# A small vision transformer block on eight cores: class-token work moved from TensorE to VectorE, warm-up products regrouped, causal mask products narrowed

## The chip, the cores and the metric

One Trainium2 chip. The program runs on 8 cores at once; each core handles 4 of the 32 images and shares nothing with the others. The metric is device time in microseconds (us) of the slowest core, from a run without the profiler in the text's table and from one profiled execution where rows of a trace are shown.

## The reference, cut to what matters

```
h   = patches(x) @ W_proj.T + b_proj           # 32 images of 128x128, 16x16 patches -> 64 tokens of 192
h   = concat([cls_tok, h], axis=1)             # one class token ahead: 65 tokens an image
xn  = layernorm(h)
q,k,v = xn @ W_Q + b_Q, xn @ W_K + b_K, xn @ W_V + b_V          # 12 heads of 64
scores = where(causal, q k^T / 8, -1e5);  z = softmax(scores) @ v
h   = h + z @ W_O + b_O
h   = h + ffn(layernorm(h))                    # 8 routed experts (top 2 of 4 groups of 2) + 1 shared, inner width 128
```

The class token is position 0 of each image, and the mask is causal, so it attends only to itself. Its row of the output depends on nothing in the image: `cls_tok`, its layernorm, its value, that value through `W_O`. It is the same for all images and is computed once on every core. The patch tokens do attend to it, so its key is needed too.

## The kernel before, in words

Everything is float32, except the constant products that only keep TensorE busy (`keep_warm`, bfloat16, 128x128 by 128x512) and the mask products. A core has 256 patch tokens (2 tiles of 128 rows, `t` = 0 and 1) and one class column. Eight PSUM banks are placed by hand. Each engine's instructions are in one hand-written order; a semaphore wait holds everything behind it on that engine.

- **Loads.** All are issued by SyncE (SP) in one queue: `crows` (class row, projection bias and output bias, 4 partitions), `first` in three pieces (projection weights with the pixels of tile 0), `pixels1` in two, `wv` in two, `wqk` in four with `small` between, `wo`, `bout`, `wffn` in three, `w2`. The trace calls them by these names.
- **Embedding.** TensorE issues 7 `keep_warm` products, waits for `ones` and `crows`, adds the projection bias to both token banks with a product of one row (`projection_bias`, L294), then for each piece of `first` two products (`embed`, L290), each of them two records in the trace. Two `keep_warm` products (L286) follow pieces 0 and 1, and `class_column` (L299) turns the normalised class row into a column with two products of one row and one column. Then tile 1's six products.
- **First layernorm.** VectorE takes the statistics from PSUM (L757, L759, L761), GpSimd (POOL) does the power -0.5 (L249), VectorE normalises (L765), TensorE turns the tile (`turn`, L304, L305). ScalarE keeps `xv` (the turned tile minus the class column, two parts, L639) and `x1` (L644).
- **Attention.** `values_first` and `values_rest` (L340, L346) make v for a tile. `class_values_first` and `class_values_rest` (L351, L358) make the class token's value as 3 single-column products each, for one half of the heads at a time; VectorE adds the bias (L804). `qk_first` and `qk_rest` (L309, L314, L316) make q and k of one half of the heads. `mask` (L321) writes the causal mask into a score bank by a product of a 128x128 identity with a 128x390 mask, both float32r; `scores` (L332) accumulates on it. There are four score units (tile, half), each of which goes: VectorE `shift` (L781 maximum, L783 difference), ScalarE `exp` (L667), VectorE `sums` (L789, L792) and `probabilities` (L797), TensorE `turn_p` (L374), ScalarE `keep_p` (L671), TensorE `values` (L385), ScalarE and VectorE `keep_z` (L677, L819), TensorE `project` (L394).
- **Class row through the output weights.** `class_rows` (L365) and `class_output` (L370) on TensorE with a copy on ScalarE between (L718); VectorE's `class_output` (L811, L813) adds the result to the rows of h0 and makes `c_h1`; its layernorm ends in the second `class_column`, which stands ahead of the second layernorm's first turn on TensorE, and ScalarE copies it into `x2` (L727).
- **Second layernorm, experts.** `residual` (L824), the same layernorm steps, `keep_x2` (L681), then `hidden_first`, `hidden_rest` (L401, L406), the router's products (L422, L427), silu, product, `down` (L438), and `gather` (L880). The change leaves this stage as it was from `hidden_first` on.

ScalarE's order in attention, which the change touches, is before:

```
            for j in range(HH):
                keep_q(0, j)
            exp(0)
            keep_q(1, 0)
            keep_k(0)
            exp(1)
...
            keep_p(0)
            keep_v(0)
```

## Time and profile before

| | |
|---|---|
| median of 3 runs | 77.89 us (77.80 to 78.63) |
| the profiled execution | 77.92 us |
| its span, slowest core (core 4) | 76.1 us |
| spans of the eight cores | 75.3, 72.8, 75.6, 76.1, 76.1, 75.7, 75.3, 75.7 us |
| busy on core 4: TensorE, VectorE, ScalarE, POOL | 92%, 47%, 26%, 10% |

The profile page and the trace show one execution. "PE" is TensorE's products, "PEld" its weight loads, "DVE" VectorE, "ACT" ScalarE, "SPq" the issuing of transfers on SyncE. L and a number is a line of the kernel before. A float32 product appears as two records. The profiled execution's time is 1.8 us above the span of its slowest core; that part lies outside the span. The chain of waits follows the last instruction back to what released each step, so its pieces add up to the span; a busy duration in a timeline can overlap its neighbour's.

### The profile page before, as it was taken

The numbers are of one execution on the slowest core, as the hardware profiler recorded it, in microseconds if no ns is written. First come the engines' busy times: TensorE is split into PE (matmuls) and PEld (weight loads), VectorE is DVE, ScalarE is ACT, GpSimd is POOL, SyncE is SP. The second block draws the span as 40 slices with busy tenths as digits, with TensorE's granted clock in tenths as the row PEclk, the third lists the DMA queues.
The fourth block names the chain that finished last, engine by engine and source line by source line (L and its number), as shares of the span: only waits on it lengthen the run. The fifth ranks groups of instructions, "written<-read, shape, count | busy, mean of one in ns | idle before, by whom it ended". The sixth has DMA issues, their size and how long they took to land.

```text
span 76.1 us, 1442 instructions; the slowest of 8 cores (72.8 to 76.1 us)
## 1 busy us (share of the span) xinstructions
PE 69.7 (92%) x559; PEld 52.9 (69%) x559; DVE 35.7 (47%) x114; ACT 19.9 (26%) x53; POOL 7.5 (10%) x28
## 2 busy tenths in 40 slices
PE   5999999959999999799989996999979999999950
PEld 2275878937787779487957686599967896967530
DVE  0430303241320606970699966520459891726870
ACT  6000001060400600956093411310850403003100
POOL 2250000237500000000000022110000000000000
DMA  0797899999998000000000000000000000000003
GB/s 4 216 227 184 265 317 263 316 323 331 320 324 322 23 0 0 0 0 0 9 0 0 4 9 0 0 0 0 0 0 0 0 9 0 4 0 0 0 2 103
DMA packets 2902, 6.80 MB, mean 89 GB/s; under 512 B 456, under 2 KB 1484, under 8 KB 2896
## 3 DMA queue, kind: packets, MB, share of 16 engines
q1 hardware_dynamic: 2896, 6.72, 29.4%
q8 instruction: 4, 0.07, 0.4%
q14 instruction: 2, 0.02, 0.1%
HBM read 6.52 MB, written 0.20 MB: 88 GB/s over the span
## 4 chain that ended last, share of the span: by engine, by line
PE 76%; DVE 14%; ACT 3%; issue 3%; POOL 1%
PE bank L401 11%; PE bank L438 9%; PE bank L290 9%; PE bank L286 8%; PE bank L309 7%; PE bank L406 6%; PE bank L340 4%; PE bank L332 2%; DVE s L783 2%; PE bank L346 2%; DVE smax L781 2%; PE bank L294 2%; PE bank L314 2%; PE bank L299 2%; PE bank L394 2%
## 5 line engine op out<-in xcount | busy, mean ns | idle before, releaser
L401 PE MATMUL bank<-x,wffn 128*128 128x257 f32 (+2 forms) x48 | 8.9, 331 | 0.1
L286 PE MATMUL bank<-const-bfloat16-1.0 128*128 128x512 bf16 x17 | 7.5, 556 | 0.8 <-PEq L1026 0.8
L401 PEld LDWEIGHTS bank<-x,wffn 128*128 128x128 f32 x48 | 7.3, 191 | 1.1 <-issue 0.6
L438 PE MATMUL bank<-w,hid 128*128 128x192 f32 x36 | 7.5, 343 | 0.5 <-DVE hid L869 0.5
L438 PEld LDWEIGHTS bank<-w,hid 128*128 128x128 f32 x36 | 5.7, 189 | 2.3 <-issue 1.3
L880 DVE SCALAR_TENSOR_TENSOR acc<-bank,cw,acc 128x192 f32<-128x192 f32 x16 | 5.9, 410 | 1.6 <-PE bank L438 1.6
L688 ACT ACTIVATE silu<-bank 128x257 f32<-128x257 f32 x9 | 3.2, 386 | 10.6 <-PE bank L406 10.5
L869 DVE TENSOR_TENSOR hid<-bank,silu 128x257 f32<-128x257 f32 x9 | 3.8, 419 | 4.6 <-ACT silu L688 4.6
L309 PE MATMUL bank<-x,wqk 128*128 128x260 f32 x24 | 5.8, 391 | 0.0
L406 PE MATMUL bank<-x,wffn 64*128 64x257 f32 (+2 forms) x48 | 5.3, 346 | 0.0
L394 PE MATMUL bank<-wo,z 128*128 128x192 f32 x24 | 4.5, 332 | 0.8 <-DVE z L819 0.8
L309 PEld LDWEIGHTS bank<-x,wqk 128*128 128x128 f32 x24 | 4.4, 190 | 0.9 <-issue 0.3
L290 PE MATMUL bank<-first 128*128 128x192 f32 x12 | 4.8, 554 | 0.0
L394 PEld LDWEIGHTS bank<-wo,z 128*128 128x128 f32 x24 | 3.8, 190 | 1.1 <-ACT z L677 1.1
L406 PEld LDWEIGHTS bank<-x,wffn 64*128 64x128 f32 x48 | 3.6, 186 | 1.4 <-issue 1.2
L290 PEld LDWEIGHTS bank<-first 128*128 128x128 f32 x12 | 3.6, 329 | 0.8 <-issue 0.7
L340 PE MATMUL bank<-wv,xv 128*128 128x384 f32 x8 | 3.1, 505 | 1.2 <-ACT xv L639 0.8
L627 ACT COPY h<-bank 128x192 f32<-128x192 f32 x2 | 0.6, 318 | 13.5 <-DVE stats L757 13.5
L781 DVE TENSOR_REDUCE smax<-bank 128x6 f32<-128x390 f32 x4 | 2.2, 558 | 3.9 <-PE bank L332 3.9
L286 PEld LDWEIGHTS bank<-const-bfloat16-1.0 128*128 128x128 bf16 x17 | 2.1, 130 | 2.5 <-issue 2.5
L651 ACT ACTIVATE q<-bank,small 128x256 f32<-128x256 f32 x6 | 2.7, 473 | 4.4 <-PE bank L314 4.4
L667 ACT ACTIVATE s<-s 128x390 f32<-128x390 f32 x4 | 2.1, 527 | 6.2 <-DVE s L783 6.2
(124 smaller groups left out, 106.4 us busy)
## 6 DMA issues: line engine op xcount, KB each, us to landing
wffn<-w_ffn SPq DMA_DIRECT2D x3, 576.0 KB, 10.3
first<-w_and_x SPq DMA_DIRECT2D x3, 320.0 KB, 5.2
w<-w SPq DMA_DIRECT2D x1, 864.0 KB, 13.4
wqk<-w_qk SPq DMA_DIRECT2D x2, 384.0 KB, 8.6
wo<-w_o SPq DMA_DIRECT2D x1, 576.0 KB, 8.9
pixels<-x SPq DMA_DIRECT2D x2, 192.0 KB, 7.7
wv<-w_v SPq DMA_DIRECT2D x1, 384.0 KB, 8.2
wqk<-w_qk SPq DMA_DIRECT2D x2, 192.0 KB, 8.7
```

The source lines that it names most:

```text
L286: pe.matmul(dst[:], warm, nc.const_aps.tensor(1.0, [P, 512], BF16), start=True, stop=True)
L290: return pe.matmul(token_bank(t)[:, 0:D], pixels[:, c, :], wproj[:, c, :], start=False, stop=(c == KC - 1))
L309: pe.matmul(chunk_bank(half, j, kind)[:, cols], w, x1_flat(0)[:, cols], start=True, stop=False, skip_group_check=True)
L340: pe.matmul(value_bank(t, half)[:, 0:HD // 2], xv[:, 0, ts], wv[:, half * (HD // 2):(half + 1) * (HD // 2)], start=True, stop=False)
L394: mm = pe.matmul(project_bank(t)[:, 0:D], z[:, j, t, :], wo[:, j, :], start=(j == 0), stop=(j == HP - 1))
L401: pe.matmul(hidden_bank(e, n)[:, cols], wffn[:, e, n * P:(n + 1) * P], x2[:, 0, cols], start=True, stop=False, skip_group_check=True)
L406: mm = pe.matmul(hidden_bank(e, n)[:, cols], wffn[rows, e, 2 * P:3 * P], x2[rows, 1, cols], start=False, stop=True, skip_group_check=True)
L438: mm = pe.matmul(y_place(e, t), hid[:, e, t * P:(t + 1) * P], w2[:, e, :], start=True, stop=True)
L688: nc.scalar.activation(silu[:, e % 3, :], hidden_bank(e, 0)[:, 0:TC], ACT.Silu).then_inc(silu_done, 1)
L781: nc.vector.tensor_reduce(smax[:, u, :], unit, AX_X, ALU.max).then_inc(s_max, 1)
L869: nc.vector.tensor_tensor(hid[:, e, :], hidden_bank(e, 1)[:, 0:TC], silu[:, e % 3, :], ALU.mult).then_inc(f_prod, 1)
L880: ins = nc.vector.scalar_tensor_tensor(out=acc[:, t, :], in0=y, scalar=cw[:, t, e:e + 1], in1=acc[:, t, :], op0=ALU.mult, op1=ALU.add)
```

## The change

- TensorE begins with 11 constant products in place of 7, and the two after each of the first two pieces of `first` go. Tile 0's projection bias moves behind its fourth embedding product, tile 1's behind tile 0's sixth; both now wait for a transfer of its own (`bproj`).
- The class row arrives on all 128 partitions with the same row as a column beside it (`crows`, 128 x 194). VectorE normalises both directly. The first `class_column` goes, and with it the twelve single-column value products of each half's pair of functions. The class token's value is made by VectorE with six `tensor_tensor_reduce` instructions on 128 x 192 float32 with `wv_t`, a turned copy of the value weights (576 KB more to load, ahead of `wo`).
- `bproj` and `crows` are issued by ScalarE.
- The mask is made of two bfloat16 products per unit, each 64x64 by 64x390 on its own half of rows and columns, at the start of `scores(u)`.
- `values_first(0)` waits for one part of `xv` instead of two. `class_rows` moves ahead of `values_rest(1)`; `class_output` ahead of `values(1)`.
- ScalarE does `keep_q(1, 0)` and `keep_k(0)` ahead of `exp(0)`, `keep_q(1, 1)` and `keep_k(1)` ahead of `exp(1)`, its class copy after `keep_p(0)`, and `keep_x2(0)` ahead of the class column's copy.
- The second class column moves behind `turn(turned_2(0), ...)`, with one `keep_warm` product after it in place of two. The sum `c_base` of VectorE moves from the start into `class_output`.

```diff
         causal = sb("causal", [P, NK])
-        ident_r = sb("ident_r", [P, P], F32R)
-        causal_r = sb("causal_r", [P, SU], F32R)
+        ident_b = sb("ident_b", [P, DH], BF16)
...
+        crows = sb("crows", [P, D + 2])
+        c_row, c_column = crows[:, 0:D], crows[:, D:D + 2]
+        bproj = sb("bproj", [1, D])
         bout = sb("bout", [P, D])
...
         c_base = sb("c_base", [IMG, D])
         c_h1 = sb("c_h1", [IMG, D])
         c_out = sb("c_out", [IMG, D])
-        c_xn = sb("c_xn", [1, 2 * P])
-        c_stats = sb("c_stats", [1, 6])
-        c_mv = sb("c_mv", [1, 2])
+        c_xn = sb("c_xn", [P, D])
+        c_prod = sb("c_prod", [P, D])
+        c_stats = sb("c_stats", [P, 6])
+        c_mv = sb("c_mv", [P, 2])
...
                 sp.dma_start(first[:, 2 * c:2 * c + 2, :], w_and_x0[:, 2 * c:2 * c + 2, :]).then_inc(d_first[c], 16)
             for c in range(2):
...
                     sp.dma_start(small[:], smalls).then_inc(d_small, 16)
+            sp.dma_start(wv_t[:], w_v_turned).then_inc(d_wvt, 16)
             sp.dma_start(wo[:], w_o).then_inc(d_wo, 16)
             sp.dma_start(bout[:], b_out_rows).then_inc(d_bout, 16)
             for i in range(3):
...
-                                 start=False, stop=(c == KC - 1))
...
             def projection_bias(t):
-                pe.matmul(token_bank(t)[:, 0:D], ones[:], bproj, start=True, stop=False)
-
-            def class_column(dst, value, done):
-                pe.wait_ge(c_step, value)
+                pe.matmul(token_bank(t)[:, 0:D], ones[:], bproj[:], start=(t == 1), stop=False)
+
+            def class_column(dst):
                 for part in range(2):
-                    mm = pe.matmul(dst[:, part:part + 1], c_xn[:, part * P:(part + 1) * P], ones[:, 0:1],
+                    mm = pe.matmul(dst[:, part:part + 1], c_xn2[:, part * P:(part + 1) * P], ones[:, 0:1],
                                    start=True, stop=True)
-                mm.then_inc(done, 1)
+                mm.then_inc(c_col2, 1)
...
 
             def mask(u):
-                pe.matmul(score_bank(u)[:, 0:SU], ident_r[:], causal_r[:], start=True, stop=False,
-                          skip_group_check=True)
+                for h in range(2):
+                    hs = slice(h * DH, (h + 1) * DH)
+                    pe.matmul(score_bank(u)[hs, 0:SU], ident_b[hs, :], causal_b[hs, :], start=True, stop=False,
+                              skip_group_check=True)
 
             def scores(u):
                 t, half = UNITS[u]
...
                 for j in range(HH):
                     for i in range(2):
...
-            keep_warm(7, bank[3])
-            pe.wait_ge(ones_set, 1)
-            pe.wait_ge(d_cls, 16)
-            for t in range(NT):
-                projection_bias(t)
+            keep_warm(11, bank[3])
             for c in range(3):
                 pe.wait_ge(d_first[c], 16)
                 embed(0, 2 * c)
                 mm = embed(0, 2 * c + 1)
-                if c < 2:
-                    keep_warm(2, bank[3])
-                if c == 0:
-                    class_column(column_bank, 5, c_col)
+                if c == 1:
+                    pe.wait_ge(ones_set, 1)
+                    pe.wait_ge(d_bproj, 16)
+                    projection_bias(0)
             mm.then_inc(tok_done, 1)
+            projection_bias(1)
             keep_warm(1, bank[3])
...
-            pe.wait_ge(c_col_kept, 1)
             pe.wait_ge(d_wv[0], 16)
-            pe.wait_ge(xv_kept, 2)
+            pe.wait_ge(xv_kept, 1)
             values_first(0)
-            class_values_first(0)
             pe.wait_ge(xn1, 2)
             turn(turned(1), 1, x1_turned)
             pe.wait_ge(d_wv[1], 16)
+            pe.wait_ge(xv_kept, 2)
             values_rest(0)
-            class_values_rest(0)
 
...
+            pe.wait_ge(c_col_kept, 1)
...
             for j in range(HH):
-                if j == 1:
-                    pe.wait_ge(c_val_kept, 1)
                 if j == 2:
                     pe.wait_ge(v_kept, 2)
                 for kind in range(2):
                     qk_first(0, j, kind, every)
-            pe.wait_ge(consts, 2)
-            mask(0)
-            pe.wait_ge(xv_kept, 4)
-            mask(1)
...
+            pe.wait_ge(consts, 2)
+            pe.wait_ge(xv_kept, 4)
             scores(0)
             scores(1)
...
             pe.wait_ge(q_kept, HH + 1)
             pe.wait_ge(k_kept_1, 1)
             values_first(1)
-            pe.wait_ge(s_shifted, 1)
-            mask(2)
-            pe.wait_ge(s_shifted, 2)
-            mask(3)
-            pe.wait_ge(k_kept_1, 2)
-            class_values_first(1)
             pe.wait_ge(q_kept, HH + 2)
             pe.wait_ge(p_done, 1)
             turn_p(0)
+            pe.wait_ge(d_wo, 16)
+            pe.wait_ge(c_val_kept, HP)
+            pe.wait_ge(k_kept_1, 2)
+            class_rows()
             values_rest(1)
-            class_values_rest(1)
             pe.wait_ge(q_kept, HP)
             pe.wait_ge(k_kept_1, HH)
+            pe.wait_ge(s_shifted, 2)
             scores(2)
             scores(3)
             pe.wait_ge(p_kept, 1)
             values(0)
             pe.wait_ge(p_done, 2)
             turn_p(1)
-            pe.wait_ge(d_wo, 16)
-            pe.wait_ge(c_val_kept, 2)
-            class_rows()
+            pe.wait_ge(c_rows_kept, 1)
+            pe.wait_ge(pick_set, 1)
+            class_output()
             pe.wait_ge(v_kept_1, 2)
             pe.wait_ge(p_kept, 2)
             values(1)
-            pe.wait_ge(c_rows_kept, 1)
-            pe.wait_ge(pick_set, 1)
-            class_output()
             pe.wait_ge(p_done, 3)
             turn_p(2)
             pe.wait_ge(s_shifted, 3)
...
-            pe.wait_ge(c_out_kept, 3)
-            class_column(class_bank, 10, c_col2)
 
             early, late = slice(0, P), slice(P, TC)
             pe.wait_ge(xn2, 1)
             turn(turned_2(0), 0, x2_turned)
-            keep_warm(2, bank[6])
+            pe.wait_ge(c_out_kept, 3)
+            pe.wait_ge(c_step2, 5)
+            class_column(class_bank)
+            keep_warm(1, bank[6])
             pe.wait_ge(d_ffn[0], 16)
             pe.wait_ge(x2_kept, 1)
...
+            act.dma_start(bproj[:], b_proj).then_inc(d_bproj, 16)
+            act.dma_start(crows[:], cls_rows).then_inc(d_cls, 16)
...
-            exp(0)
             keep_q(1, 0)
             keep_k(0)
-            exp(1)
+            exp(0)
             keep_q(1, 1)
             keep_k(1)
+            exp(1)
             keep_q(1, 2)
             keep_k(2)
             keep_p(0)
+            act.wait_ge(c_rows_done, 1)
+            nc.scalar.copy(c_part[:], class_bank[:, 0:D]).then_inc(c_rows_kept, 1)
             keep_v(0)
             keep_v(1)
             exp(2)
             keep_z(0)
             keep_p(1)
...
             repeat_h1(1)
+            keep_x2(0)
             act.wait_ge(c_col2, 1)
             nc.scalar.copy(x2[:, :, TP], class_bank[:, 0:2]).then_inc(c_col2_kept, 1)
-            keep_x2(0)
             keep_x2(1)
...
+            def class_values():
+                dve.wait_ge(d_wvt, 16)
+                for j in range(HP):
+                    if j > 0:
+                        dve.wait_ge(c_val_kept, j)
+                    nc.vector.tensor_tensor_reduce(c_prod[:], wv_t[:, j, :], c_xn[:], 1.0, bv[:, j:j + 1],
+                                                   ALU.mult, ALU.add, c_val[:, j:j + 1]).then_inc(c_val_kept, 1)
...
             def class_output():
+                dve.wait_ge(d_bout, 16)
+                nc.vector.tensor_tensor(c_base[:], c_row[0:IMG], bout[0:IMG], ALU.add).then_inc(waited, 1)
+                dve.wait_ge(waited, 1)
                 dve.wait_ge(c_out_done, 1)
...
             dve.wait_ge(d_cls, 16)
-            class_deviation(c_row[0:1], 0)
-            nc.vector.tensor_tensor(c_base[:], c_row, c_bout, ALU.add).then_inc(waited, 1)
-            class_normalise(c_row[0:1], 0)
-            dve.wait_ge(c_col, 1)
-            nc.vector.tensor_scalar(cneg[:], column_bank[:, 0:2], -1.0, None, ALU.mult).then_inc(cneg_kept, 1)
-            nc.vector.tensor_copy(x1[:, :, :, NQ], column_bank[:, 0:2].unsqueeze(2).to_broadcast([P, 2, IMG])
-                                  ).then_inc(c_col_kept, 1)
+            class_deviation(c_row, c_mv, c_stats, c_step)
             dve.wait_ge(consts, 1)
-            nc.vector.tensor_copy(ident_r[:], ident[:])
-            nc.vector.tensor_copy(causal_r[:].rearrange("p (n c) -> p n c", c=NK),
+            for h in range(2):
+                hs = slice(h * DH, (h + 1) * DH)
+                nc.vector.tensor_copy(ident_b[hs, :], ident[hs, hs])
+            nc.vector.tensor_copy(causal_b[:].rearrange("p (n c) -> p n c", c=NK),
                                   causal[:].unsqueeze(1).to_broadcast([P, 2 * HH, NK])).then_inc(consts, 1)
+            dve.wait_ge(c_step, 4)
+            nc.vector.tensor_scalar(x1[:, :, :, NQ], c_column.unsqueeze(2).to_broadcast([P, 2, IMG]),
+                                    c_mv[:, 0:1], c_mv[:, 1:2], ALU.subtract, ALU.mult).then_inc(c_col_kept, 1)
+            nc.vector.tensor_scalar(c_xn[:], c_row, c_mv[:, 0:1], c_mv[:, 1:2], ALU.subtract, ALU.mult
+                                    ).then_inc(c_step, 1)
+            dve.wait_ge(c_col_kept, 1)
+            nc.vector.tensor_scalar(cneg[:], x1[:, :, 0, NQ], -1.0, None, ALU.mult).then_inc(cneg_kept, 1)
...
-            class_values(0)
             for j in range(HH):
                 keep_k(j)
+            dve.wait_ge(c_step, 5)
+            class_values()
             shift(0)
             shift(1)
             sums(0)
...
-            class_values(1)
...
+        "w_v_turned": w_v.reshape(D, hp, 128).transpose(2, 1, 0),
...
-        "cls_rows": np.broadcast_to(np.stack([np.asarray(cls_tok).reshape(D), np.asarray(L0_tok_b_proj),
-                                              np.asarray(L0_attn_b_O)]), (images, 3, D)),
+        "b_proj": np.asarray(L0_tok_b_proj)[None],
+        "cls_rows": np.concatenate([np.broadcast_to(cls, (128, D)), cls[:128, None],
+                                    np.concatenate([cls[128:], cls[128:]])[:, None]], 1),
```

## Rows read from the trace of the kernel before

**Rows 1.** Spans and granted clock of the cores
```profile
core 1: 72.8 us, clock 0.996
...
core 4: 76.1 us, clock 1.000
```

**Rows 2.** Chain of waits, core 4, first half: start us, us, what
```profile
0.78 3.15 PE bank L286 x7
3.92 1.57 PE bank L294 x4
...
7.93 0.94 PE bank L299 x4
8.87 1.58 PE bank L290 x4
...
15.55 0.38 DVE stats L757
...
16.16 0.64 ACT xv L639 x2
...
18.46 0.56 PE bank L351 x6
...
20.71 2.83 PE bank L309 x12
```

**Rows 3.** Timeline of TensorE, core 1: start, us, instruction, [idle before <-releaser]
```profile
4.73 0.92 PE L290 MATMUL bank<-first 128*128 128x192 f32 x4
...
8.91 0.92 PE L290 MATMUL bank<-first 128*128 128x192 f32 x4 [1.02 <-DMA first<-w_and_x]
```

**Rows 4.** Chain of waits, core 1, embedding
```profile
2.04 6.83 DMA first<-w_and_x
...
12.25 0.38 DVE stats L757
```

**Rows 5.** Landing times of the three issues of `first`, core 4
```profile
DMA to landing us min/median/max: 3.4/5.2/7.6
```

**Rows 6.** The page, what the DMA engines moved in 40 slices of 1.9 us
```profile
GB/s 4 216 227 184 265 317 263 316 323 331 320 324 322 23 0 0 0 0 0 9 0 0 4 9 0 0 0 0 0 0 0 0 9 0 4 0 0 0 2 103
```

**Rows 7.** Timeline, core 4, attention, two engines
```profile
29.12 0.56 DVE L781 TENSOR_REDUCE smax<-bank 128x6 f32<-128x390 f32 x1 [3.16 <-PE bank L332]
...
31.72 1.53 PE L340 MATMUL bank<-wv,xv 128*128 128x384 f32 x4 [0.43 <-ACT k L657]
...
32.08 0.56 DVE L797 TENSOR_TENSOR pn<-s,rsum 128x384 f32<-128x384 f32 x1
```

**Rows 8.** Chain of waits, core 4, from the first scores to the experts' end
```profile
30.32 0.53 ACT s L667
...
33.25 0.35 PE bank L321 x2
33.61 0.56 PE bank L351 x6
34.17 0.39 PE bank L374 x3
...
35.97 0.87 PE bank L332 x24
...
47.89 0.53 PE bank L299 x4
...
48.79 0.43 PE bank L286 x2
...
49.34 1.58 PE bank L401 x12
...
70.23 0.79 PE bank L447 x16
```

**Rows 9.** Instruction forms, VectorE: count | busy us, mean ns
```profile
L841 DVE TENSOR_TENSOR g_cmp<-g_cmp,least 128x192 f32<-128x192 f32 x1 | 0.3, 349 | 0.0
...
L891 DVE TENSOR_TENSOR c_base<-crows 4x192 f32<-4x192 f32 x1 | 0.3, 336 | 0.0
```

More of the change, by code:

```diff
@@ L18, with vit_tower @@
 SUM_EPS = 1e-06
-def vit_tower(nc, w_and_x0, x_1, w_qk, w_v, w_o, w_ffn, w_2, smalls, b_out_rows, cls_rows, out):
+def vit_tower(nc, w_and_x0, x_1, w_qk, w_v, w_v_turned, w_o, w_ffn, w_2, smalls, b_out_rows, b_proj, cls_rows, out):
     D = out.shape[1]
@@ L74, in vit_tower @@
         wv = sb("wv", [P, HD + HH * P])
+        wv_t = sb("wv_t", [P, HP, D])
         wo = sb("wo", [P, HP, D])
@@ L211, in _ @@
         def _(sp):
-            sp.dma_start(crows[:], cls_rows).then_inc(d_cls, 16)
             for c in range(3):
@@ L347, in values_rest @@
                               start=False, stop=True).then_inc(v_done, 1)
-            def class_values_first(half):
-                for j in range(HH):
-                    pe.matmul(class_value_banks[half][:, j:j + 1],
-                              wv[:, (half * HH + j) * P:(half * HH + j + 1) * P], x1[:, 0, 0, NQ:NK],
-                              start=(j == 0), stop=False, skip_group_check=True)
-            def class_values_rest(half):
-                rows = (LOW, HIGH)[half]
-                for j in range(HH):
-                    mm = pe.matmul(class_value_banks[half][:, j:j + 1], wv[rows, HD + j * P:HD + (j + 1) * P],
-                                   x1[rows, 1, 0, NQ:NK], start=False, stop=True, skip_group_check=True)
-                mm.then_inc(c_val_done, 1)
             def class_rows():
@@ L1009 @@
     gate = np.asarray(L0_ffn_gate_weight).T
+    cls = np.asarray(cls_tok).reshape(D)
     arrays = {
```

58 lines of the change are left out of this document (26 added, 32 removed).

## The prediction, made before the change was run

> **What bounds the kernel now.** I read four views. First the spans of the cores [rows 1]: seven cores lie between 75.3 and 76.1 us, and core 1 needs 72.8. All run one program, so the 3.3 us between core 1 and core 4 show what a core can gain with no change of its work. The second view, the chain of waits of both, shows where it is: at the start. On core 4 seven constant products fill 0.78 to 3.93, 0.45 each, which is TensorE at 1.2 GHz; then come one-row bias products (1.57 us for four records) and, after two embedding products, one-column products (0.94 us) [rows 2]. The four records of an embedding piece still take 1.58 us at 8.87 [rows 2]; on core 1 the same four take 0.92 with their tail, already at 4.73, right behind the bias [rows 3]. So core 1 got 2.4 GHz behind its seven constant products. The other cores got it only at 12 to 13 us, after a stretch that had neither one-row nor one-column products in it. Core 1 then waits for data: its third piece of `first` landed 6.83 us after its issue at 2.04 [rows 4], and TensorE stood 1.02 us for it [rows 3].
>
> The third view, the timeline of the attention stage, shows three different limits. Up to the scores TensorE is the bound: VectorE idles 3.16 us ahead of the first maximum [rows 7]. At 31.72 TensorE had waited 0.43 for a k that ScalarE keeps behind an exponential [rows 7]. From 36.86 to 46.6 the chain runs through VectorE almost alone. From the experts on it is TensorE again, and the change leaves that stage alone. The last view is the table of forms, for prices.
>
> Sums are made on the profiled execution, 77.92 us for a span of 76.1; it is within 0.03 us of the median of the runs, so I use 1.8 us outside the span and no other correction.
>
> **The start.** After the change eleven constant products run to 0.78 + 11 x 0.45 = 5.7 us at most. On core 4 the pieces of `first` landed 3.4, 5.2 and 7.6 us after their issues [rows 5], the first issue standing at 1.18 and the third at 2.04, that is at about 4.6, 6.8 and 9.6. So piece 0 is there when the constants end, and unbroken full products reach 5.7 + 1.58 = 7.3 us, twice what core 1 needed. I take every core to be at 2.4 GHz before the third piece lands. Even at 1.2 GHz the fourth product and bias 0 would end at 7.3 + 1.6 + 0.8 = 9.7, so what precedes the third piece is covered by its landing. The start becomes a transfer's.
>
> When does that piece land? SP issues `first` 0.44 us sooner, as `crows` is gone from ahead of it. Against that `crows` grows from 9 to 99 KB and moves on another queue at the same time; 90 KB more at the 216 or 227 GB/s of these slices [rows 6] is 0.4 us. The two cancel: 9.6 us on the slowest core, with 0.4 either way. From the start of the third piece's products to the second tile's statistics core 1 takes 12.25 - 8.91 = 3.34 [rows 3, 4]. The bias of tile 1 now lies inside it: two of the four records of 1.57 us at 1.2 GHz, 0.39 each, at best half that at 2.4 GHz, so 0.33 to 0.4. Statistics of tile 1: 9.68 + 3.34 + 0.33 = 13.35 instead of 15.55 [rows 2]. **Gain 2.2.**
>
> VectorE's own start (class statistics, casts, the two forms of the class row) hangs on `crows`, and GpSimd's identity and mask stand behind its power. The steps after the landing come to some 4.5 us and no longer wait for TensorE's column, so a landing at 3 to 4 us ends them by 8.5, ahead of tile 0's statistics at about 10.5. That is the cover; if `crows` lands later than about 6, it is gone and each us costs one. I take nothing.
>
> **Values of tile 0.** Waiting for one part of `xv` takes half of 0.64 [rows 2]: 0.3. Two groups of single-column products of 0.56 go, one at 18.46 and its like for the remaining rows after `values_rest` [rows 2]: 1.1. What could be late next: `x1` of tile 1 is copied by ScalarE within 0.7 us of its turn, under `values_rest` (0.84); v must be kept before the third pair of q and k, 1.9 us behind, and took 1.1; the weights had landed. So q and k start at 17.1 instead of 20.71. **Gain 1.4, in all 3.6.**
>
> **Mask and class values on VectorE.** A mask product pair went at 0.35 for two [rows 8], 0.17 each. The new one has 390 columns too; its halves use different rows and columns of the array, like the score products. I take 0.17 again (0.35 if the halves run one after the other, which is 0.2 more at each unit, 0.3 to 0.8 in all; nothing in the trace speaks for less than 0.1). For units 0 and 1 it only changes place. Six reducing products of 128x192: no such instruction is in the trace. The lower bound is the product of two float32 tiles of that size from SBUF, 0.349 [rows 9], with 0.04 for each wait on the one before; the upper is the 390-element reduction, 0.57 with its step [rows 7]. I take 0.45, nearer the first because of the element count: 2.7 us, 3.4 at the upper bound. VectorE's gap there is 3.16 [rows 7], 3.3 with the mask ahead, and the chain has another 0.9 behind it, since `exp(0)` now waits for q and k in any case. It costs nothing up to 0.7 each. `wv_t` takes the place in the queue of `wo`, long landed; everything behind it lands 2 us later, with 10 us and more in hand.
>
> **ScalarE's order and the second half.** I count from the start of q and k, A. Before, the scores of unit 2 started at 35.97 - 20.71 = A + 15.26 [rows 2, 8]. TensorE had ended `qk_rest(1)` at 31.72 - 0.43 = A + 10.58 [rows 7]; the k it then waited for stood behind `exp(0)`, 0.53 [rows 8], so without it k is kept by A + 10.4 and the 0.43 go; `values_first(1)` 1.53 gives A + 12.1. `exp(0)` now starts at A + 10.4, 0.8 later than before (30.32 = A + 9.6). From it to the end of unit 0's probabilities it took 32.64 - 30.32 = 2.3 [rows 7, 8], of which some was VectorE ending unit 1's shift, now already done: 1.9 to 2.3, so A + 12.3 to 12.7. TensorE waits 0.3 (up to 0.6) for `turn_p(0)`, a new wait, with `class_rows`, `values_rest(1)` and the scores queued behind. Then `turn_p` 0.39, `class_rows` at 0.66 (six products where eight took 0.79 [rows 8]), `values_rest` 0.84, one mask 0.17: A + 14.4. Gone are two masks (0.35) and two class groups (0.56 each) [rows 8]. **Gain 0.85.** `class_rows` was free before, under VectorE's chain; now it is on the path.
>
> **Behind the scores.** `c_base` (0.336, [rows 9]) moves from an idle VectorE to just ahead of `class_output`, where VectorE is the chain: it delays `keep_z(2)` and with it all later projections. **Loss 0.36.** At the second layernorm the interval from 47.89 to 49.34 is 1.45 [rows 8]: class column 0.53, turn 0.37, two constants 0.43, 0.12 of issue. Now the turn goes first, ScalarE copies it (0.4) under column and one constant (0.75), so 1.1. **Gain 0.35.** The second tile's normalised rows come 2.4 us after the last projection, and TensorE asks for them at 1.1 + 1.58 = 2.7, so this is kept.
>
> Sum: -2.2 - 1.4 - 0.85 + 0.36 - 0.35 = -4.45, and 77.92 - 4.45 = 73.5; with the ends of the terms (landing 0.4 either way, mask 0.5, `turn_p` 0.3) 72.9 to 74.6. A core whose pieces land like core 1's would be 0.7 faster still, 72.7, so I lean slightly down and say **73.4**.
>
> **Rivals.**
>
> *The clock falls in the waits.* The change takes the four constant products out of the waits for the pieces of `first`. At 2.4 GHz TensorE then has some 2 us of work between 5.0 and 9.6. Against a fall speaks the 1.02 us wait of core 1 [rows 3], after which the products were still at full clock; for it, that the new waits come one after another and may be 2 us long where a piece lands late. "TensorE: Matmul & The Clock Gate" of the Trainium skill, section "HAM oscillation — how this bites in real kernels", describes this case: short bursts of products between transfer waits go back to half clock, burst after burst; by that rule the time would be this rival's. Its price from rows: the third piece 1.58 instead of 0.66, bias 0.79 for 0.33, a constant 0.45 for 0.22, and some of tile 1's products at half clock: 1.6 us and more. **75.1**, chance 0.17; one core in eight is enough.
>
> *Slower than before.* The same, but the clock stays at 1.2 GHz until q and k, as tile 1's products, the wait for the layernorm and the values are broken work too. Twelve more records lose 0.23 each (2.8) and values and turns lose 2.7 (their 2.4 GHz time again): 75.1 + 4 = **79**. It decides from the point where the clock is still down in `values_first(0)` at about 17 us. Before, it rose at 12 to 13 with such waits behind it. Chance 0.05.
>
> *The reducing products are dear.* At 1.2 us each they end 3.9 us past the scores, and 3 of it reaches `turn_p(0)`: **76.5**. No row speaks for it but the absence of one. Chance 0.05.
>
> **How the numbers follow.** Forecast 0.70, clock in the waits 0.17, slower 0.05, dear products 0.05, others on either side 0.03. The range 72.4 to 75.6 holds the forecast and most of the first rival, and leaves about 0.16 out. One per cent, 0.8 us, is about what a measurement of this kernel tells from no change. Only the slower rival and a remainder lie above 78.7: faster 0.91, same 0.03, slower 0.06.
>
> **What would show it.** In the profile after: all eight spans within 1 us; embedding records at 0.33 rather than 0.53 from the third piece on, on every core, and TensorE waiting for `first`; six VectorE instructions over `wv_t` ahead of the first maximum, with idle time left; a wait of TensorE for `pn` ahead of L374's first; `c_base` in the chain ahead of `class_output`. Wrong it would be by a core with embedding products at 0.53 behind 9.6 us, by a third piece that lands past 10.5, or by the first maximum waiting for VectorE's own work.

## The result and the profile after

The changed kernel took 78.92 us (median of 21 runs, 77.84 to 80.53), the kernel before 77.89 us (21 runs, 77.59 to 78.69). By the medians it is 1.3% slower. The ratio over the runs in which no die lags is 1.0064 (95% interval 1.0033 to 1.0095), and it leaves out most runs of the changed kernel, because the falls described below look like a lagging die. Either way the two differ by less than 2%. Forecast were 73.4 us and a range of 72.4 to 75.6: the measured time lies far above it, and the change gains nothing.

First the spans and granted clocks of the cores in the profiled execution, which took 78.92 us:

```profile
core 0: 77.1 us, clock 0.930
core 1: 72.1 us, clock 1.000
...
core 3: 75.3 us, clock 0.949
core 4: 76.2 us, clock 0.955
core 5: 71.0 us, clock 1.000
core 6: 75.7 us, clock 0.955
```

Core 7 (71.2 us) is as core 5, and core 2 has 73.1 us at 0.977. So three cores (1, 5 and 7) kept the full clock and need 71.0 to 72.1 us; core 1 of before had 72.8 [rows 1]. The other five show less, and 73.1 to 77.1 us. Over the 21 runs 86 of 168 core records (one core in one run) are below 0.985; such a record is called fallen from here on. Those above it have a median span of 72.05 (70.8 to 73.7), those below 75.8 (73.0 to 78.7). With eight cores a coin flip on each makes it near certain that the slowest has fallen: no run of the 21 has fewer than two fallen cores.

The chain of waits of core 0, which fell (start us, us, what):

```profile
1.18 7.16 DMA first<-w_and_x
...
8.38 1.65 PE bank L293 x4
10.03 0.94 PE bank L297 x2
...
14.02 1.92 PE bank L293 x6
...
18.32 0.38 DVE stats L731
...
22.05 2.83 PE bank L311 x12
```

and of core 5, which did not:

```profile
1.64 6.34 DMA first<-w_and_x
...
8.03 0.92 PE bank L293 x4
8.95 0.52 PE bank L297 x2
...
9.79 1.13 PE bank L293 x6
...
12.14 0.38 DVE stats L731
...
15.88 2.83 PE bank L311 x12
```

From piece 1's products to tile 1's statistics core 0 takes 9.9 us (8.38 to 18.32). Core 5 got piece 1 sooner, and its first row here is the third piece's; the six products ahead of the statistics (L293 x6) take 1.13 us there and 1.92 on core 0. Core 0's TensorE in stretches (second column: length; then busy time and records, granted clock, DMA share and rate):

```profile
6.00:8.00 2.00, 0.00 (x0) 1.00 0.91 206
8.00:10.00 2.00, 1.62 (x5) 0.56 0.98 301
...
16.00:18.00 2.00, 2.00 (x7) 0.50 1.01 352
18.00:20.00 2.00, 1.65 (x7) 0.88 1.00 325
```

TensorE did nothing from 6 to 8 us, because piece 1 landed at 8.34. With the first product behind that wait the granted clock is half, 1.2 GHz (0.56 over 8 to 10, 0.50 from 9 on), and it is full again only at 18.5 (0.88 over 18 to 20). On the other four fallen cores it fell 0.6 to 1.9 us after the long wait had ended, so a group of products behind the wait can still be fast. Each embedding group of four costs 1.58 to 1.65 us instead of 0.92 [rows 2 to 4]. In half-microsecond stretches of this kind the five fallen cores show the half level for 10.2 us (core 0), 6.8 (cores 3, 4 and 6) and 3.4 (core 2).

The work from A to H is the same on all cores of one kernel, to 0.02 us; the stretches on either side of it vary by 0.1. This table reads four points from the timelines: S, the statistics of tile 1; A, the first q product; M, the maximum of score unit 2; H, the first expert product.

| | S, unfallen | S, fallen | S to A | A to M | M to H | H to end |
|---|---|---|---|---|---|---|
| before | 12.25 (core 1) | 14.67 to 15.55 (clock late) | 5.09 | 16.22 | 12.49 | 26.8 |
| forecast | 13.35 at worst | - | 3.69 | 15.37 | 12.50 | 26.8 |
| after | 12.14 to 13.16 | 14.33 to 18.32 | 3.65 to 3.78 | 15.74 | 12.57 | 26.8 |

The forecast row takes the forecast gains from the row before. So the change did what was forecast from S on but for 0.4 us, and a core that keeps its clock has a span within 0.6 us of the 71.6 that the forecast makes. The rest of the loss is ahead of S.

A second thing was late there. Core 1 of after, timeline (the column in brackets is idle time ahead and what ended it):

```profile
7.07 0.36 DVE L724 BATCH_NORM_STATS2 c_stats<-crows 128x6 f32<-128x192 f32 x1 [7.07 <-DMA crows<-cls_rows]
...
10.08 0.39 DVE L881 CAST ident_b<-ident 64x64 bf16<-64x64 f32 x2 [2.25 <-POOLq L265]
...
11.25 0.16 DVE L890 TENSOR_SCALAR cneg<-x 128x2 f32<-128x2 f32 x1
11.32 0.36 DVE L731 BATCH_NORM_STATS2 stats<-bank 128x6 f32<-128x192 f32 x1
...
13.39 0.30 PE L306 MATMUL bank<-ident,xn 128*128 128x128 f32 x1 [0.93 <-DVE xn L739]
```

`crows` landed at 7.0 (5.9 to 8.8 on the eight cores), not at 3 to 4. VectorE was ready for tile 0 only 4.25 us later, and TensorE waited 0.93 us for the first normalised tile. Tile 1's statistics followed 1.84 us behind tile 0's on this core, so a core where `crows` lands at 8.5, as on core 0, can't have S ahead of about 14.6 (an estimate from these two), whatever its clock.

Further down, on core 5: the reducing product is the custom instruction of 0.42 plus a read of 0.08, the chain shows the mask pair at 0.28 and `class_rows` at 0.77, and `turn_p(0)` waits 0.30. The view names ScalarE's q for that wait, but the q that this product needs was kept at 27.19; unit 0's probabilities ended at 28.24, 0.15 ahead of its start, so it waited for them, as forecast.

```profile
20.71 0.41 DVE L780 CUSTOM_DVE_ANT_0 c_prod<-wv_t,c_xn,small 128x192 f32<-128x192 f32 x1
...
24.09 0.56 DVE L755 TENSOR_REDUCE smax<-bank 128x6 f32<-128x390 f32 x1 [0.21 <-PE bank L337]
...
28.39 0.52 PE L366 MATMUL bank<-ident,pn 128*128 128x128 f32 x3 [0.30 <-ACT q L631]
```

```profile
23.05 0.28 PE bank L325 x2
...
28.39 0.52 PE bank L366 x3
28.91 0.77 PE bank L357 x12
...
30.52 0.28 PE bank L325 x2
...
36.80 0.35 DVE c_base L793
...
42.97 0.11 PE bank L306
...
44.13 1.58 PE bank L393 x12
```

### The profile page after: what moved, and what is told of

It is laid out like the page before. It is cut to its first block, busy times and chain, and to the rows that moved or that the text cites. A ratio compares the mean times of both kernels' runs of the same rounds, so it can differ in the third digit from the quotient of the medians.

```text
span 77.1 us, 1406 instructions; the slowest of 8 cores (71.0 to 77.1 us)
## 1 busy us (share of the span) xinstructions
PE 67.1 (87%) x533; PEld 49.3 (64%) x534; DVE 38.1 (49%) x124; ACT 19.9 (26%) x53; POOL 7.4 (10%) x28
## 4 chain that ended last, share of the span: by engine, by line
PE 65%; DVE 13%; DMA 9%; ACT 5%; issue 3%; POOL 1%; SPq 1%; DVEq 0%
PE bank L393 11%; DMA first<-w_and_x 9%; PE bank L430 9%; PE bank L293 9%; PE bank L311 7%; PE bank L398 6%; PE bank L337 3%; PE bank L316 3%; PE bank L297 2%; PE bank L351 2%; PE bank L345 2%; PE bank L386 2%; ACT q L631 2%; DVE z L806 1%; DVE s L757 1%
## 5 line engine op out<-in xcount | busy, mean ns | idle before, releaser
L289 PE MATMUL bank<-const-bfloat16-1.0 128*128 128x512 bf16 x15 | 6.4, 569 | 0.8 <-PEq L1019 0.8
L293 PE MATMUL bank<-first 128*128 128x192 f32 x12 | 4.1, 487 | 2.4 <-DMA first<-w_and_x 2.4
L293 PEld LDWEIGHTS bank<-first 128*128 128x128 f32 x12 | 3.0, 279 | 3.4 <-DMA first<-w_and_x 2.7
L293 PE MATMUL bank<-first,pixels 128*128 128x192 f32 x12 | 4.3, 527 | 0.0
L293 PEld LDWEIGHTS bank<-first,pixels 128*128 128x128 f32 x12 | 3.9, 335 | 0.3 <-issue 0.2
## 6 DMA issues: line engine op xcount, KB each, us to landing
wffn<-w_ffn SPq DMA_DIRECT2D x3, 576.0 KB, 12.8
```

Of the source, the lines that this page charges most:

```text
L289: pe.matmul(dst[:], warm, nc.const_aps.tensor(1.0, [P, 512], BF16), start=True, stop=True)
L293: return pe.matmul(token_bank(t)[:, 0:D], pixels[:, c, :], wproj[:, c, :], start=(c == 0 and t == 0), stop=(c == KC - 1))
```

## The experiments

All but 11 and 12 were timed in rounds with the kernel before on the same chip; those two are one profiled execution each. 1 to 4 ran on one chip, 5 to 12 on a second, 13 to 15 on a third. The kernel before falls too, if more rarely: 6 of 56 core records beside experiments 1 to 4, 24 of 88 beside 5 to 8 (9 of them in two runs of 87 us), 13 of 80 beside 9 to 12.

**1. Fill the waits.** Nothing but constant products put into the waits of the changed kernel.

```diff
                 embed(0, 2 * c)
                 mm = embed(0, 2 * c + 1)
+                if c == 0:
+                    keep_warm(5, bank[3])
                 if c == 1:
...
                     projection_bias(0)
+                    keep_warm(3, bank[3])
```

> The changed kernel with constant products put back into the waits for the pieces of `first`: five after piece 0, three after bias 0. Theory (the clock falls in these waits, everything else of the change works): no core shows a granted clock under 0.99, all spans between 71 and 73 us, about 73.5 to 74.5 us in all. Rival (the fall comes from the one-row bias products or from the load of all eight cores, not from the empty waits): some cores still fall to 0.93 to 0.98 and the time stays above 76.

75.29 us (74.56 to 75.47), ratio 0.968 (0.959 to 0.978); no record of 32 fallen, spans 71.4 to 73.3 in the profiled execution. The empty waits brought the clock down; some 3 to 4 us of time hung on eight constants of 0.21 us each (3.6 by the two medians, which come from two chips). Core 5, TensorE's timeline and then the chain:

```profile
8.15 0.92 PE L293 MATMUL bank<-first 128*128 128x192 f32 x4 [1.53 <-DMA first<-w_and_x]
...
11.67 1.14 PE L293 MATMUL bank<-first,pixels 128*128 128x192 f32 x6
```

```profile
1.25 7.05 DMA crows<-cls_rows
```

Behind five constants a wait of 1.53 us is left, and tile 1's products still run at the full clock. The time is above what was expected, since on the two slowest cores (0 and 5) the chain starts with `crows`, which lands at 8.1 and 8.3 and holds VectorE up: S is 14.25 and 14.42. The same eight constants are in experiments 5 to 8, where 12 of 192 records are fallen, so they make falls rare and don't exclude them.

**2. Eleven constants in the kernel before.**

```diff
-            keep_warm(7, bank[3])
+            keep_warm(11, bank[3])
```

> The kernel before with eleven constant products ahead of its one-row bias products in place of seven, nothing else. Theory (unbroken full products at the start raise the clock early on each core): embedding records at 0.33 from the first piece on nearly every core, 74.5 to 75.5 us against 77.9. Rival (the clock rises where it did, at 12 to 13 us, for another reason): four constants more cost their own 1.7 us, 78 to 79.5 us.

77.89 us (75.45 to 78.84 in four runs). Neither expectation holds in full: six cores of the profiled execution had spans of 72.3 to 73.3, as core 1 of before; two had 77.0. On one of those, TensorE's timeline:

```profile
0.78 4.85 PE L286 MATMUL bank<-const-bfloat16-1.0 128*128 128x512 bf16 x11 [0.78 <-PEq L1026]
5.56 1.64 PE L294 MATMUL bank<-crows,ones 1*128 1x192 f32 x4
7.13 1.65 PE L290 MATMUL bank<-first 128*128 128x192 f32 x4
...
10.51 1.65 PE L290 MATMUL bank<-first 128*128 128x192 f32 x4
...
14.06 1.14 PE L290 MATMUL bank<-first,pixels 128*128 128x192 f32 x6
```

All eleven constants ran at 1.2 GHz (0.44 each), the one-row products came next, and the full clock came only behind 12.8. The profile's granted clock reads 1.00 over all of this, so a clock that comes late is seen in the durations and not in the granted clock. The longer lead helps most cores: 4 of 31 unfallen records have such a late span (above 74.5 us), against 37 of 50 in the kernel before on the same chip. On cores 3, 4 and 6 of the changed kernel the eleven also ran at 1.2 GHz, full embedding products followed, and the clock rose within those. No unfallen record of the changed kernel is late (0 of 82). That the bias behind the first piece did this is not shown: experiment 3 has it ahead again, and none of its 26 unfallen records is late either.

**3. Bias first, waits empty.** Both bias products moved ahead of piece 0 in the changed kernel.

```diff
             keep_warm(11, bank[3])
+            pe.wait_ge(ones_set, 1)
+            pe.wait_ge(d_bproj, 16)
+            for t in range(NT):
+                projection_bias(t)
...
-                    projection_bias(0)
...
-            projection_bias(1)
```

> The changed kernel with both one-row bias products moved back ahead of the first piece, the waits for `first` still empty. Theory (the empty waits bring the clock down; the one-row products behind them only delay its return): cores still fall, but are back some 2 us sooner, worst spans 74 to 76 us, 76 to 77.5 us in all. Rival (the one-row products in the middle are what brings it down): no core falls, 73.5 to 74.5 us.

75.78 us (75.1 to 76.83), ratio 0.974 (0.962 to 0.986); 6 of 32 records fallen, the worst span 75.0. Core 7, TensorE's timeline:

```profile
5.56 1.09 PE L297 MATMUL bank<-bproj,ones 1*128 1x192 f32 x4
...
9.11 2.71 PE L293 MATMUL bank<-first 128*128 128x192 f32 x8 [1.61 <-DMA first<-w_and_x]
...
12.04 1.51 PE L293 MATMUL bank<-first,pixels 128*128 128x192 f32 x6
```

The time is a little below the expected 76 to 77.5. A wait of 1.61 us brought core 7 down here, one of 0.83 us core 0; on core 5 a wait of 1.57 did not, nor one of 1.89 on core 2, so the length of a wait alone does not decide. The fall needs no one-row product behind the wait, but falls are rarer than in the changed kernel (6 of 32 against 86 of 168). Whether the place of the one-row products or the later and so shorter waits do this, no run separates. Both fallen cores of the profiled execution were at the half level for 3.4 us, and no one-row product stands in those stretches.

**4. The kernel before, waits empty.** Eleven constants in front, the four in the waits removed.

```diff
-                if c < 2:
-                    keep_warm(2, bank[3])
```

> The kernel before with eleven constants in front and the four constants in the waits for `first` taken out, its one-row and one-column products where they were. Theory (empty waits): cores fall as in the changed kernel, worst spans 77 to 80 us, 79 us or more in all, clearly slower than the same kernel with the four. Rival (the waits do nothing): the same time as with the four, 74.5 to 75.5 us.

77.83 us (77.77 to 77.94), ratio 1.003 (0.996 to 1.009), 5 of 40 fallen against 1 of 32 with the four. The kernel before with its seven constants and the four in the waits had 6 of 56 on this chip, so that falls come more often is not shown, and the time is that of experiment 2: both are set by cores where the clock comes late. This experiment decides nothing.

**5. VectorE's start.** On top of 1: GpSimd's constants and VectorE's casts ahead of the class row's steps, `c_xn` behind the second normalisation.

```diff
-            inverse_deviation(c_mv[:, 1:2], c_step, 3)
             step(nc.gpsimd.memset(ident[:], 0.0))
...
             pool.sem_inc(consts, 1)
+            inverse_deviation(c_mv[:, 1:2], c_step, 3)
```

> The kernel with filled waits, and GpSimd's identity and mask and VectorE's casts made ahead of the class row's steps, c_xn behind the second tile's normalisation: from the landing of `crows` to VectorE's readiness 1.9 us instead of 4.3. Theory (`crows` lands at 6 to 9 us and VectorE then keeps TensorE waiting 0.7 to 0.9 us for the first normalised tile): that wait goes, 0.6 to 1.0 us less than with filled waits alone, about 74.4 us. Rival (the third piece of `first` bounds the start): no change, 75.2 us.

75.2 to 75.6 us in the three runs without a fallen core, ratio 0.966 (0.960 to 0.973); the other three (78.17 to 79.06) had one fallen core each. TensorE no longer waited for the normalised tile, but a transfer took its place at once: the slowest core's tile 1 statistics stood at 14.6, as in 1 (14.4). On that core (4) it is not the third piece but the second, piece 1, in the chain:

```profile
1.17 7.52 DMA first<-w_and_x
```

It landed at 8.7; the third piece's products followed behind the bias and three constants without a wait. The rival was right that the start is a transfer's and that nothing is gained, though it named the third piece.

**6. `crows` first on SyncE.** On top of 1.

```diff
+            sp.dma_start(crows[:], cls_rows).then_inc(d_cls, 16)
             for c in range(3):
...
-            act.dma_start(crows[:], cls_rows).then_inc(d_cls, 16)
```

> The kernel with filled waits, and `crows` (99 KB) issued by SyncE ahead of `first` instead of by ScalarE. Theory (on its own queue it is starved by the big pieces): it lands by 4 us, VectorE is ready long before tile 0, `first` lands 0.3 to 0.8 us later; net 0 to 0.5 us less than with filled waits alone, 74.7 to 75.3 us. Rival (99 KB take that long on any queue): it lands at 6 us or later and everything is later, 76 us.

75.0 to 75.45 us without the two runs with a fallen core; `crows` landed at 2.7 to 3.9. In experiment 1 the same 99 KB landed at 5.7 to 8.3 on ScalarE's queue, behind nothing but the small `bproj`: 3.5 us later in the median. All spans lie between 72.6 and 73.2, where 1 had 71.4 to 73.3: no time gained, the spread gone.

**7 and 8. `c_base`, and ScalarE's order.** 7 is 5 with `c_base` behind `probabilities(1)`; 8 is 7 with ScalarE's old order.

```diff
             probabilities(1)
+            dve.wait_ge(d_bout, 16)
+            nc.vector.tensor_tensor(c_base[:], c_row[0:IMG], bout[0:IMG], ALU.add).then_inc(waited, 1)
...
+            exp(0)
             keep_q(1, 0)
             keep_k(0)
-            exp(0)
+            exp(1)
             keep_q(1, 1)
             keep_k(1)
-            exp(1)
```

> As the run before the last (filled waits, VectorE's start in the new order), and c_base made behind the probabilities of unit 1, where VectorE waits for scores, instead of in class_output. Theory: the 0.35 us of c_base leave the chain, 0.3 to 0.4 us less, 74.0 us. Rival (something else is late there): no change.

> As the run with c_base moved, with ScalarE's old order: exp(0) ahead of q and k of the second half, exp(1) ahead of the next pair. Theory: TensorE waits 0.4 us for k ahead of values_first(1) and no longer 0.3 for turn_p(0): 0.0 to 0.3 us slower. Rival (the order was worth all of the 0.85 us): 0.8 us slower.

7: 74.31 to 74.46 us in the three runs without a fallen core (77.93 to 78.44 in the three with), ratio 0.954 (0.948 to 0.960), M to H 12.19 instead of 12.57: the 0.38 as expected. 8: A to M 15.38 instead of 15.74 on all eight cores. ScalarE's new order costs 0.36 where I had counted it as the gain of a 0.43 us wait; neither theory expected that sign. With the old order `values_first(1)` waits 0.27 and starts at A + 10.87, only 0.12 later than with the new one; but `exp(0)` starts at A + 9.47 and not A + 10.49, the probabilities no longer keep `turn_p(0)` waiting, and it starts at A + 12.24 instead of A + 12.58. In the noisier total (74.5 to 75.2 in the three runs without a fallen core, 76.4 to 76.61 in the others) this does not show, as the start of each core varies by more.

Run 7 also shows how a filled wait still fails. Core 5, TensorE's timeline:

```profile
5.33 1.25 PE L289 MATMUL bank<-const-bfloat16-1.0 128*128 128x512 bf16 x5
9.05 0.92 PE L293 MATMUL bank<-first 128*128 128x192 f32 x4 [2.46 <-DMA first<-w_and_x]
...
11.41 1.49 PE L293 MATMUL bank<-first 128*128 128x192 f32 x4
```

Piece 1 landed at 9.0, TensorE stood 2.46 us in spite of five constants, and the products from 11.4 on are slow (1.49 for four), with the granted clock at half from 10.7 to 17.6; this core needed 76.6 us, the others 71.2 to 72.6.

**9. Biases in the wait, more constants.** On top of 8.

```diff
                 if c == 0:
-                    keep_warm(5, bank[3])
-                if c == 1:
                     pe.wait_ge(ones_set, 1)
                     pe.wait_ge(d_bproj, 16)
                     projection_bias(0)
-                    keep_warm(3, bank[3])
+                    projection_bias(1)
+                    keep_warm(7, bank[3])
+                if c == 1:
+                    keep_warm(2, bank[3])
             mm.then_inc(tok_done, 1)
-            projection_bias(1)
```

> As the run with ScalarE's old order, but both bias products directly behind piece 0 (in the wait for piece 1) with seven constants behind them, two constants ahead of piece 2. Theory (tile 1's bias lies on the path behind the third piece; a longer filled wait also keeps the clock): from tile 0's statistics to tile 1's 2.6 us or less instead of 3.0, fewer or no cores that fall; 73.4 to 74.4 us. Rival (one-row products in the wait count as little as an empty wait): more cores fall than before, 75 us or more.

73.45 us (73.36 to 73.77), ratio 0.939 (0.934 to 0.945); none of 48 records fallen, spans 70.5 to 71.7. From tile 0's statistics to tile 1's 2.38 us instead of 3.01 (2.7 on two of the eight cores).

**10. `crows` behind piece 0 on SyncE**, on top of 9, a move of one issue.

> As the run before, `crows` issued by SyncE behind piece 0 instead of by ScalarE. Theory (in one queue it no longer competes with pieces out of turn): it lands at about 5 to 6 us on every core, pieces 1 and 2 at 0.3 to 0.5 later than at best but with less spread between cores; 73.4 to 74.2 us. Rival: no difference to the run before.

74.13 us (73.55 to 83.53); `crows` landed at 4.2 to 5.0. Four of the 5 fallen records of 48 are in the run of 83.53, on the four cores of one die, and one in a run of 76.75; the other four runs took 73.55 to 74.18. No better than 9.

**11. `class_rows` in its old place**, on top of 8, with its copy and `class_output`.

> As the run with ScalarE's old order, with class_rows, its copy and class_output back in their old places. Theory (class_rows is on the path ahead of values_rest(1)): from the first q and k product to the maximum of unit 2 it takes 0.6 to 0.8 us less than 15.38, and the stretch behind it stays at 12.2. Rival (another wait takes its place): less than 0.3 gained or given back behind.

A to M 14.60 instead of 15.38, M to H 12.19 as before. The 0.78 are the whole of `class_rows`; nothing took its place. (One core fell in this one execution; its time, 76.93 us, says no more.)

**12. The wide mask**, on top of 8.

```diff
-        ident_b = sb("ident_b", [P, DH], BF16)
-        causal_b = sb("causal_b", [P, SU], BF16)
+        ident_b = sb("ident_b", [P, P], F32R)
+        causal_b = sb("causal_b", [P, SU], F32R)
...
-                for h in range(2):
-                    hs = slice(h * DH, (h + 1) * DH)
-                    pe.matmul(score_bank(u)[hs, 0:SU], ident_b[hs, :], causal_b[hs, :], start=True, stop=False,
-                              skip_group_check=True)
+                pe.matmul(score_bank(u)[:, 0:SU], ident_b[:], causal_b[:], start=True, stop=False,
+                          skip_group_check=True)
```

> As the run with ScalarE's old order, the mask again as one float32r product of 128x128 by 128x390 per unit, at the start of scores. Theory (the two 64x64 bfloat16 halves run side by side, the pair as long as the one): both stretches unchanged, 8.27 and 15.38. Rival (the halves run partly one after the other, 0.28 where the one took 0.17): 0.1 less up to the first maximum, 0.2 less up to that of unit 2.

A to M 15.89 instead of 15.38, M to H 12.34 instead of 12.19: wrong for both theories, the narrow pair is the cheaper one. Its width and its type changed together, so which of the two makes it cheaper is not shown. In the timelines of core 1, first with the wide mask, then (experiment 8) with the pair, for unit 2:

```profile
32.34 0.45 PE L323 MATMUL bank<-causal_b,ident_b 128*128 128x390 f32 x1
32.72 0.92 PE L335 MATMUL bank<-k,q 64*64 64x65 f32 x24
```

```profile
30.82 0.35 PE L325 MATMUL bank<-causal_b,ident_b 64*64 64x390 bf16 x2
31.01 0.86 PE L337 MATMUL bank<-k,q 64*64 64x65 f32 x24
```

The score products follow 0.38 behind the wide one and 0.19 behind the pair.

**13 to 15.** 13 is 9 and 11 together. 14 is 9 without its nine constants in the waits. 15 is the changed kernel again, on the same chip.

> The run with both biases in the wait, seven and two constants and ScalarE's old order, with class_rows, its copy and class_output in their old places. If the terms add: 0.78 less than 73.45, 72.7 us, and no core that falls.

> The run with both biases in the wait (73.45 us, no fallen core in 48), with its nine constants in the waits taken out and nothing else. Theory (the constants in the waits are what keeps the clock): falls return in a tenth or more of the core records, 76 us or more. Rival (the place of the biases did it): still none, 73.5 us.

> The changed kernel once more, beside the others on one chip: half of its core records fallen, 78 to 80 us.

| | us | cores 0 to 3: fallen | cores 0 to 3: spans |
|---|---|---|---|
| before | 77.96 | | |
| 13 | 73.85 (73.17 to 74.25) | 0 of 40 | 69.5 to 71.0 |
| 14 | 76.04 (74.96 to 77.0) | 10 of 24 | 69.9 to 74.3 |
| 15 | 78.92 (77.68 to 79.86) | 24 of 40 | 70.9 to 77.7 |

On this chip cores 4 to 7 also show a granted clock of 0.81 in the middle of the kernel, in the profiled executions from 23 or 24 to 39 us in 13 and 14, with and without constants in the waits. It puts their records near 0.96, so only cores 0 to 3 are counted. Run 13 has the shortest spans of all on these, 71.0 at worst; with 1.8 us outside that would be 72.8 us, but 73.17 is the best that was measured. 14 and 13 ran on this one chip and differ in the nine constants and in the place of `class_rows`, far behind the start; 14 and 9 differ in the nine constants alone, on two chips. Both pairs say that the constants in the waits take the falls away. The kernel before had 17 of 68 fallen on these cores, four of them in one run of 99.51 us. 15 repeats the result. Its core 6 stood 2.18 us for piece 1 and core 2 stood 1.95 for the third piece without a fall, while a wait of 1.04 came ahead of the one on core 0: the empty waits are the cause, but which of them brings a core down stays open.

## Why the prediction was wrong, by its own steps

- **The failed step: "I take every core to be at 2.4 GHz before the third piece lands."** Each core did reach 2.4 GHz early, but it was not asked whether they stay there. That stood among the rivals as "The clock falls in the waits", at 0.17. It is what happened, on half of all core records, and the counting was wrong too: one core in eight is enough, so at a chance of one half per core the forecast's case hardly exists, while 0.70 was put on it. The Trainium skill (TensorE: Matmul & The Clock Gate, "HAM oscillation — how this bites in real kernels") describes a kernel in which a wait of 3 to 5 us for a transfer between short bursts of products sends TensorE back to half clock, so that the next burst starts cold. This case's runs agree in kind: 0 of 32 fallen with the waits filled (experiment 1), 10 of 24 with them empty (14). But the waits that did it here were shorter, 0.83 to 3.18 us, and the clock fell behind some of them and not behind every one.
- **The evidence against it was too thin.** I took core 1's 1.02 us wait as a measure. The waits that came in the profiled execution were 1.33 to 2.42 us on the five fallen cores, 0.19 to 1.02 on the three others. The landings of before that should have been read are those of piece 1: median 3.5 to 6.5 us after issue by core, so up to 8.1; TensorE, done with piece 0 at 5.9, had to stand 2 us.
- **Its price was mis-sized:** 1.6 us and 75.1 in the rival. Core 0 had S at 18.32, and experiment 1's latest core, whose `crows` and second piece came about as late, had 14.42, with the piece 0.2 us sooner, so the fall cost some 3.7 us. I let the clock come back at 12 to 13 as before; on core 0 it came back at 18.5. In the changed kernel one-row biases stand in the slow stretch (behind 10.0 and 12.5 on core 0). Over the profiled executions of the changed kernel and of those built on it, ten fallen cores had a one-row product in that stretch: it lasted 3.4 us (one), 6.8 (eight) and 10.2 (one). Five had none in it (core 2 of after, two each in experiments 3 and 14): 3.4 each. The long stretches and the one-row products go together, but no run changes the one-row products alone; that they prolong it is not shown.
- **The rival "Slower than before" hit the number, 79, by luck.** Its sign was a clock still down in `values_first(0)`. On all five fallen cores the clock was back before that product (core 0: 18.5 against 19.45), and part of the lost time was `crows` and not the clock.
- **`crows`** was to land at 3 to 4 us and landed at 5.9 to 8.8. The step named its bound ("later than about 6") and took nothing. On the latest core it cost about 1.1 us of the start: S of 14.42 in experiment 1, where nothing fell, against 13.35. That and the 0.5 us that the stretches behind S missed are the 1.6 us between the sum, 73.5, and the profiled execution of experiment 1, 75.12. So the forecast would have been short by this much without any fall. Experiment 6: on SyncE ahead of the rest `crows` lands at 2.7 to 3.9, and a piece of `first` bounds the start in its place.
- **S to A:** forecast a gain of 1.4, measured 1.43 on the fallen cores and 1.31 on core 1. **c_base:** loss 0.36, measured 0.38 (experiment 7). **The class column behind the turn:** forecast 0.35, measured 1.45 - 1.16 = 0.29 (42.97 to 44.13).
- **A to M:** forecast 0.85, measured 0.48. `class_rows` costs 0.78, not 0.66 (experiment 11); the mask pair 0.28 ahead of scores, not 0.17; ScalarE's order, taken as the gain of a wait of 0.43 less a new one of 0.3, is a net loss of 0.36 (experiment 8).
- **Reducing products:** taken at 0.45 each, 0.42 and 0.08 and up to 0.66 on core 5, 3.2 us in all, ended 0.2 us ahead of the scores: hidden, as forecast. The mask was expected neutral; against a wide one in the same place it gains 0.51 up to M and 0.15 behind it (experiment 12).

## What to carry to other kernels

A constant product in a wait is not idle work: before taking one out, read on every core how long the wait then is, and not only the core whose clock was good. For a time that is the slowest of eight cores, the chance that all is well on one core has to be raised to the eighth power. A step that moves beside another engine's work is priced by what is then ahead of its consumer: the class rows were free behind the probabilities and cost their full 0.78 us ahead of the scores.

## What the runs showed of the hardware

- With empty waits for the pieces of `first` the granted clock fell to half on 86 of 168 core records; with constant products in the waits on 0 of 32 (experiment 1), 0 of 48 (9) and 12 of 192 (5 to 8). The waits ahead of a fall were 0.83 to 3.18 us, and waits of 1.57, 1.89, 1.95 and 2.18 us went without one.
- It fell up to 2.1 us after the wait had ended, and stayed at the half level for 3.4 us on five cores without a one-row product in the stretch, and for 3.4 to 10.2 us on ten cores with one (core 0 of after: 8.3 to 18.5).
- Over constants of 128x512 at 0.44 us each, that is at 1.2 GHz, the profile's granted clock read 1.00 (experiment 2, core 2: clock 1.000 at a span of 77.0).
- On one chip the granted clock of cores 4 to 7 was 0.81 from about 24 to 39 us; A to M took 15.5 to 15.6 us there and 14.6 on cores 0 to 3 (experiment 13).
- A 99 KB transfer issued at 1.25 us by ScalarE's queue beside 960 KB on SyncE's landed at 5.9 to 8.8; issued first on SyncE's it landed at 2.7 to 3.9.
- One float32r product of 128x128 by 128x390 ahead of 64x64 float32 products held them 0.38 us, two bfloat16 64x64 by 64x390 products 0.19.
